# Attention inside a fused layer: rows of the next head group loaded in two parts, and the start of the projections reordered

## The edit

The load of a group's rows, one event at step 7 before, becomes two: key rows at step 1, query rows with slopes and values at step 5. The key rows of group 1 are placed right after those of group 0, and their split, with the high part of the query rows, is done on GpSimd in the last projection block, ahead of the last store of values; the query rows have a staging tile of their own there (the two weight buffers). GpSimd waits for the rows of the group before and only then checks the weight pieces, and splits after them. The values have a semaphore of their own, and ScalarE no longer waits at step 2 for the stored values, since the tile in question lies elsewhere. At the start, the wait on the weights is separate from those on the constants and on m; the weights are split in two column parts; VectorE normalises the first block before it forms the low part of the weights; and the first products begin with the high part of x, those with its low part last.

```diff
--- before.py
+++ after.py
@@ -43,7 +43,7 @@
-LOADS = 7 * GH + 1
+ROWS = 7 * GH
 FIRST_ROWS = 6 * GH
@@ -100,7 +100,7 @@
     eng.dma_start(env["vg"][u][:, 0:ST * GH * VW].rearrange("p (q c) -> p q c", q=QB),
-                  env["vs"][n].rearrange("q p t c -> p q (t c)")).then_inc(env["loaded"][u], 16)
+                  env["vs"][n].rearrange("q p t c -> p q (t c)")).then_inc(env["values_in"][u], 16)
@@ -129,7 +129,7 @@
 P_SLOTS = 3
-LOAD_STEP = 7
+KEYS_STEP, QUERIES_STEP = 1, 5
 LAYER1_PIECES = 2 * D * HID // (P * W_PIECE)
@@ -222,8 +222,10 @@
         out += values
-        if s == LOAD_STEP and n + 1 < GROUPS:
-            out.append(("load", n + 1, None))
+        if s == KEYS_STEP and 0 < n < GROUPS - 1:
+            out.append(("load", n + 1, 0))
+        if s == QUERIES_STEP and n + 1 < GROUPS:
+            out.append(("load", n + 1, 1))
         if n == GROUPS - 2 and s == FLAG_STEP:
@@ -362,10 +364,10 @@
         first_hi = [sb(f"first_hi{r}", [P, S], F32R) for r in range(2)]
-        vt = [sb(f"vt{u}", [P, HG, NT, GH, VW]) for u in range(2)]
         w_raw = sb("w_raw", [P, DC, 3 * D])
         w_lo = sb("w_lo", [P, DC, 3 * D], F32R)
+        vt = [sb(f"vt{u}", [P, HG, NT, GH, VW]) for u in range(2)]
         m_col = sb("m_col", [P, 1])
@@ -385,7 +387,8 @@
         rank_raw = env["raw"][1][:, 0, :].rearrange("p (a k) -> p a k", a=2)
-        w_in = sem("w_in")
+        W_COLS = (slice(0, 2 * D), slice(2 * D, 3 * D))
+        w_in, m_in, consts_in = sem("w_in"), sem("m_in"), sem("consts_in")
         ramp_in = sem("ramp_in")
@@ -415,9 +418,9 @@
             sp.dma_start(xs[0][:, :, :], x_blocks[0]).then_inc(x_first, 16)
-            sp.dma_start(consts[:, :], env["consts_in"]).then_inc(w_in, 16)
+            sp.dma_start(consts[:, :], env["consts_in"]).then_inc(consts_in, 16)
             sp.dma_start(w_raw[:, :, :], w_kqv.rearrange("(c p) n -> p c n", p=P)).then_inc(w_in, 16)
-            sp.dma_start(m_col[:, :], m.rearrange("h a b -> h (a b)").unsqueeze(1).broadcast_to([H, 8, 1])).then_inc(w_in, 16)
+            sp.dma_start(m_col[:, :], m.rearrange("h a b -> h (a b)").unsqueeze(1).broadcast_to([H, 8, 1])).then_inc(m_in, 16)
             sp.dma_start(rank_raw[:, :, :], env["rank_in"]).then_inc(rank_in, 16)
@@ -462,8 +465,13 @@
                     pool.dma_start(xs[u][:, :, :], x_blocks[g + 2]).then_inc(x_in[u], 16)
-            for g in range(BLOCKS - 3, BLOCKS):
+            for g in range(BLOCKS - 3, BLOCKS - 1):
                 store_values(g)
+            pool.wait_ge(x_t, DC * BLOCKS)
+            pool.wait_ge(kq_done, 2 * DC * QB)
+            env["split_rows"](pool, 1, 0)
+            env["split_high"](pool, 1, 1)
+            store_values(BLOCKS - 1)
@@ -516,11 +524,19 @@
+            def weights_lo(k):
+                dve.wait_ge(w_hi_done, k + 1)
+                nc.vector.tensor_tensor(w_lo[:, :, W_COLS[k]], w_raw[:, :, W_COLS[k]], w_hi[:, :, W_COLS[k]].bitcast(F32),
+                                        ALU.subtract).then_inc(w_lo_done, 1)
+
             find_stats(0)
-            dve.wait_ge(w_in, 48)
-            dve.wait_ge(w_hi_done, 1)
-            nc.vector.tensor_tensor(w_lo[:, :, :], w_raw[:, :, :], w_hi[:, :, :].bitcast(F32), ALU.subtract).then_inc(w_lo_done, 1)
             normalise(0)
+            weights_lo(0)
+            for c in range(DC):
+                x_lo(0, c)
+            weights_lo(1)
+            dve.wait_ge(m_in, 16)
+            dve.wait_ge(consts_in, 16)
             nc.vector.tensor_copy(m_hi[:, :], m_col[:, :]).then_inc(m_done, 1)
@@ -530,8 +546,6 @@
             nc.vector.tensor_copy(m_wide[:, :, :], m_b[:, :].unsqueeze(2).broadcast_to([P, QB, TB])).then_inc(m_done, 1)
-            for c in range(DC):
-                x_lo(0, c)
             find_stats(1)
@@ -555,8 +569,9 @@
         def act_program(act):
-            act.wait_ge(w_in, 48)
-            nc.scalar.activation(w_hi[:, :, :], w_raw[:, :, :], ACT.Copy).then_inc(w_hi_done, 1)
+            act.wait_ge(w_in, 16)
+            for cols in W_COLS:
+                nc.scalar.activation(w_hi[:, :, cols], w_raw[:, :, cols], ACT.Copy).then_inc(w_hi_done, 1)
             act.wait_ge(v_ones, 2)
@@ -620,9 +635,16 @@
                 for k in range(DC):
-                    if c == 0:
+                    if c == 0 and g == 0:
+                        pe.wait_ge(w_hi_done, 1)
+                        pe.wait_ge(xh_done, k + 1)
+                    elif c == 0:
                         pe.wait_ge(xl_done, DC * g + k + 1)
-                    for w, xx in ((w_hi, xh), (w_hi, xl), (w_lo, xh)):
+                    for w, xx in ((w_hi, xh), (w_lo, xh), (w_hi, xl)):
+                        if c == 0 and g == 0 and w is w_lo:
+                            pe.wait_ge(w_lo_done, 1)
+                        if c == 0 and g == 0 and xx is xl:
+                            pe.wait_ge(xl_done, k + 1)
                         last = nc.tensor.matmul(ps_kq[c % 2][:, :], w[:, k, c * P:(c + 1) * P], xx[g % 2][:, k, :],
@@ -631,6 +653,8 @@
                     pe.wait_ge(v_done, 2 * g + v)
+                else:
+                    pe.wait_ge(w_lo_done, 2)
                 for j in range(2):
@@ -656,9 +680,9 @@
+            pe.wait_ge(consts_in, 16)
             for c in range(DC):
                 turn(0, c)
-            pe.wait_ge(w_lo_done, 1)
             for g in range(BLOCKS):
@@ -677,7 +701,7 @@
-    return 16 * (LOADS * (n // 2 + 1) if n % 2 else LOADS * (n // 2) + 1)
+    return 16 * ROWS * ((n + 1) // 2)
@@ -735,12 +759,45 @@
-            return env["kq_early"][:, S:].bitcast(F32R) if r == 1 and n > 1 else env["kq_stage"]
+            if r == 0:
+                return env["kq_stage"]
+            return env["kq_early"][:, S:].bitcast(F32R) if n > 1 else env["raw_stage"]
+
+        def parts(n, r):
+
+            b, c, rows = group_rows(n)
+            return env["kq"][b][c][r][rows, :], split_hi(n, r)[rows, :]
+
+        def split_high(pool, n, r):
+
+            part, hi = parts(n, r)
+            nc.gpsimd.tensor_copy(hi, part).then_inc(split_done, 1)
+            pool.wait_ge(split_done, 4 * (n - 1) + 2 * r + 1)
+
+        def split_low(pool, n, r):
+
+            part, hi = parts(n, r)
+            nc.gpsimd.tensor_tensor(part.bitcast(F32R), part, hi.bitcast(F32), ALU.subtract).then_inc(split_done, 1)
+            pool.wait_ge(split_done, 4 * (n - 1) + 2 * r + 2)
+
+        def split_rows(pool, n, r):
+
+            split_high(pool, n, r)
+            split_low(pool, n, r)
+
+        env.update(split_high=split_high, split_rows=split_rows)
         def sp_program(sp):
+            def load_rows(n, r):
+                sp.wait_ge(split_done, 4 * (n - 1) + 2 * r + 1)
+                place_high(sp, env, n, n % 2, r, split_hi(n, r), loaded[n % 2])
+                sp.wait_ge(split_done, 4 * (n - 1) + 2 * r + 2)
+                place_low(sp, env, n, n % 2, r, loaded[n % 2])
+
             values_stored(sp, env)
                 sp.wait_ge(env["first_placed"][g], 16 * FIRST_ROWS)
+            load_rows(1, 0)
             load_ramp(sp, env, 1)
@@ -749,45 +806,31 @@
                 if what == "load":
-                    if n > 1:
+                    if n > 1 and arg == 0:
                         sp.wait_ge(pv_done, len(STEPS) * (n - 1))
-                    load_slopes(sp, env, n, n % 2, loaded[n % 2])
-                    load_values(sp, env, n, n % 2)
-                    for r in range(2):
-                        sp.wait_ge(split_done, 4 * (n - 1) + 2 * r + 1)
-                        place_high(sp, env, n, n % 2, r, split_hi(n, r), loaded[n % 2])
-                        sp.wait_ge(split_done, 4 * (n - 1) + 2 * r + 2)
-                        place_low(sp, env, n, n % 2, r, loaded[n % 2])
+                    if arg:
+                        load_slopes(sp, env, n, n % 2, loaded[n % 2])
+                    load_rows(n, arg)
+                    if arg:
+                        load_values(sp, env, n, n % 2)
                 if what == "cut":
-            def split(n, pieces_done=0):
-
-                if n > 1:
-                    pool.wait_ge(checked, CHECK_STEPS * pieces_done + 1)
-                b, c, rows = group_rows(n)
-                if n > 1:
-                    pool.wait_ge(loaded[(n - 1) % 2], placed(n - 1))
+            def split(n):
                 for r in range(2):
-                    part, hi = env["kq"][b][c][r][rows, :], split_hi(n, r)[rows, :]
-                    if n == 1 and r == 1:
-                        pool.wait_ge(loaded[1], 16 * (4 * GH + 1))
-                    nc.gpsimd.tensor_copy(hi, part).then_inc(split_done, 1)
-                    pool.wait_ge(split_done, 4 * (n - 1) + 2 * r + 1)
-                    nc.gpsimd.tensor_tensor(part.bitcast(F32R), part, hi.bitcast(F32), ALU.subtract).then_inc(split_done, 1)
-                    pool.wait_ge(split_done, 4 * (n - 1) + 2 * r + 2)
+                    split_rows(pool, n, r)
             pieces = check_pieces(env)
```

(25 more changed lines are left out.)

## The computation

```python
# L0_attn_x (2, 2048, 256), W_kqv (256, 768), m (16, 1, 1); ffn weights are ternary, hidden width 1024
def attn(x, W_kqv, m):
    k, q, v = jnp.split(x @ W_kqv, 3, axis=-1)          # then reshaped to (B, S, 16, 16)
    bias = m[None] * rel[None, None]                     # rel[q, k] = k - q
    score = jnp.einsum('bqhd,bkhd->bhqk', q, k) / 16.0 + bias
    score = jnp.where(causal, score, -jnp.inf)
    return jnp.einsum('bhqk,bkhd->bqhd', softmax(score), v).reshape(B, S, D)

def ffn(x):                                              # _tlin(x, w, s) = x @ w.T * s
    h = silu(_tlin(x, w1_w, w1_s)) * _tlin(x, w2_w, w2_s)
    h = gelu(_tlin(h, h1_w, h1_s))
    h = gelu(_tlin(h, h2_w, h2_s))
    return _tlin(h, w3_w, w3_s)

x = x + layernorm(attn(layernorm(x)))
x = x + layernorm(ffn(layernorm(x)))
```

## Baseline

| | us |
|---|---|
| median of three runs | 1621.39 (1618.68 to 1623.14) |
| the profiled execution's own time | 1624.36 |
| its span in the profile | 1622.6 |
| PE busy | 1564.0 (96%) |
| DVE busy | 1084.7 (67%) |
| ACT busy | 877.1 (54%) |
| POOL busy | 395.8 (24%) |

### Profiler output for the unedited kernel

One profiled execution on the slowest core, in us unless ns is written; L12 is line 12 of the kernel. 1 busy time (PEld: TensorE's weight loads), 2 busy tenths in 40 slices (PEclk: granted clock), 3 DMA queues, 4 the chain that ended last, 5 costly groups with the idle time before them and its releaser, 6 DMA issues.

```text
span 1622.6 us, 26347 instructions
## 1 busy us (share of the span) xinstructions
PE 1564.0 (96%) x9888; PEld 1032.4 (64%) x9888; DVE 1084.7 (67%) x2166; ACT 877.1 (54%) x1154; POOL 395.8 (24%) x261
## 2 busy tenths in 40 slices
PE   6999999999999999999999869999999999999997
PEld 5775454554544545445454358888888887888886
DVE  6779897898998989989899263444444344444443
ACT  3436666667677676776667734433434543443332
POOL 2112687865908030020313050000000000000000
PEclk9999999999999999999999989999999999999999
DMA  5425408144171330704510131222111463222221
GB/s 171 115 81 95 90 28 138 41 80 74 40 100 41 54 48 2 99 3 60 120 53 28 53 96 60 78 78 78 67 62 65 168 186 151 78 78 78 78 78 40
DMA packets 65505, 126.94 MB, mean 78 GB/s; under 512 B 8224, under 2 KB 49056, under 8 KB 59184
## 3 DMA queue, kind: packets, MB, share of 16 engines
q1 hardware_dynamic: 58352, 99.68, 25.0%
q0 software_dynamic: 7056, 25.96, 5.3%
HBM read 69.24 MB, written 30.75 MB: 62 GB/s over the span
## 4 chain that ended last, share of the span: by engine, by line
issue 45%; PE 42%; POOL 2%; DMA 2%; SPq 2%; DVE 2%; POOLq 0%; ACT 0%; ACTq 0%
PE ring L292 15%; PE att_ps_o L896 14%; PE att_ps_s L872 8%; PE att_ps_s L875 1%; DVE part_max L312 1%; PE ring L295 1%; DMA wide<-att 1%; POOL fin_h1l L1178 1%; SPq L88 1%; PE ring L882 1%; DMA raw<-in_h 1%; PE qkv_ps_kq L626 1%; POOL wide L1075 1%; PE qkv_ps_v L638 1%; PE ring L304 0%
## 5 line engine op out<-in xcount | busy, mean ns | idle before, releaser
L312 DVE TENSOR_REDUCE part_max<-ring 128x1 f32<-128x512 f32 (+3 forms) x1280 | 696.0, 603 | 85.2 <-PE ring L295 60.8
L821 ACT ACTIVATE att_probs<-att_ps_s 128x1024 f32<-128x1024 f32 (+3 forms) x640 | 544.5, 895 | 253.8 <-PE att_ps_s L875 125.9
L292 PE MATMUL ring<-wide 56*128 56x512 f32 (+3 forms) x640 | 217.1, 448 | 6.5 <-DMA wide<-att 3.9
L292 PE MATMUL ring<-att_ks,att_qs 56*128 56x512 f32 (+3 forms) x640 | 221.3, 444 | 2.1 <-issue 1.7
L1017 PE MATMUL fin_ps<-fin_hh,h1h 128*128 128x512 f32 x512 | 201.5, 394 | 10.7 <-ACT fin_ho L1225 10.7
L1017 PE MATMUL fin_ps<-fin_hl,h1h 128*128 128x512 f32 x512 | 200.4, 391 | 0.0
L1017 PE MATMUL fout_ps<-ah,wide 128*128 128x512 f32 x512 | 199.3, 389 | 0.1
L1017 PE MATMUL fout_ps<-al,wide 128*128 128x512 f32 x512 | 198.4, 388 | 0.0
L292 PEld LDWEIGHTS ring<-att_ks,att_qs 56*128 56x128 f32 x640 | 93.2, 183 | 147.7 <-DVE part_max L312 127.0
L292 PEld LDWEIGHTS ring<-wide 56*128 56x128 f32 x640 | 92.5, 185 | 145.4 <-DVE part_max L312 101.1
L872 PE MATMUL att_ps_s<-att_qs,att_ks 58*128 58x512 f32 (+3 forms) x640 | 159.8, 407 | 3.5 <-ACT att_probs L821 2.5
(11 more groups left out here) (145 smaller groups left out, 2372.9 us busy)
## 6 DMA issues: line engine op xcount, KB each, us to landing
h<-fin_ho SPq DMA_DIRECT2D x16, 1024.0 KB, 3.9
att<-h SPq DMA_DIRECT2D x8, 2048.0 KB, 9.3
raw<-in_h POOLq DMA_DIRECT2D x16, 512.0 KB, 4.7
raw<-in_h2w SPq DMA_DIRECT2D x16, 512.0 KB, 3.9
raw<-in_w POOLq DMA_DIRECT2D x10, 512.0 KB, 4.1
xs<-in_x SPq DMA_DIRECT2D x9, 512.0 KB, 4.6
vs<-qkv_vt POOLq DMA_DIRECT2D x8, 544.0 KB, 4.2
att_ks<-xo_xn SPq DMA_DIRECT2D x32, 128.0 KB
```

Source lines behind the costliest of these rows:

```text
L292: last = nc.tensor.matmul(bank[:, 0:w], env["qs"][n % 2][p][rows, t * P:(t + 1) * P], env["ks"][n % 2][p][rows, c * TB:c * TB + w], start= ...
L312: nc.vector.reduce_max(part_max[:, h, t, c:c + 1], env["ring"][at % RING][:, 0:max_width(t, c)], axis=AX.X).then_inc(env["ring_used"], 1)
L821: nc.scalar.activation(probs[k % P_SLOTS][:, 2 * p:2 * p + 2, skip:TB], ps_s[p][:, :, skip:TB], ACT.Exp).then_inc(exp_done, 1)
```

## Timing with the edit

New time over old: 0.9925, so faster.

The changed kernel takes 1612.2 us (median of 5 runs, 1610.88 to 1616.03), beside 1622.3 us for the kernel before (5 runs): a ratio of 0.9925, with a 95% interval of 0.990 to 0.995, so 8 to 16 us less.

The account below looks back on a forecast made before the run. TensorE was taken to bound projections and attention; 4.2 + 1.8 + 3.9 + 5 = 14.9 us, less about 0.5, gave 1621.4 - 14.4 = 1607.0 us, range 1600 to 1614.

Parts of the forecast that it names:

- Both stalls: In attention, TensorE standing still for the next group's rows at 170 to 175 and 275 to 280 us; both should go.
- the start: First block: normalisation about 3.6 us earlier, first product not waiting for x's low part some 0.6 us; 4.2 us kept.
- the first: Attention, 170 to 175 us: TensorE busy 3.21 of 5 us while waiting for rows; 1.8 us to be gained.
- the second: Attention, 275 to 280 us: TensorE busy 1.08 us; 3.9 us of waiting to go, plus some 5 us at half clock.
- 5 us of half clock: After the stall at 275 to 280 us: 10 us at a clock of 0.50, counted as some 5 us of full-speed work.
- two reasons: Attention row loads: two parts start some 14 and 5 us earlier, and weight fetches no longer share the transfer engines.
- the projections are bound by TensorE from there on: Projections after the first product: TensorE is the limit, so the 4.2 us gained at the start is kept.
- The 0.5 us taken off for splits beside VectorE: Last projection block: a loss of about 0.5 us for the splits that VectorE now meets there.
- The rival, splits late behind five checks: Five-piece groups: late splits hold SyncE and cuts, three stalls of 8.9 us each, 1634 us; slower was given 0.03.
- the 20 us estimated: GpSimd in attention: after up to five checks behind the rows, still about 20 us early for the next split.

## Review

### Why the prediction was right, and where it was not

The forecast was 1607.0 us and the kernel took 1612.2. Both stalls that it counted in attention went, but it put the gain at the start, and with it the sum, too high.

The main cause of the gain: TensorE no longer stops for the rows of group 2 near 275 us. In the kernel before it waited there from 275.3 to 279.2 us and then ran 10 us at half clock; matmul by matmul, the changed kernel gained 8.0 us over that stretch, of 12.7 us between the two profiled executions (medians: 1622.3 to 1612.2 us, ratio 0.990 to 0.995). Below, the lead is how much earlier a matmul starts than the same one in the kernel before.

**The two stops for rows.** The forecast took 1.8 us for the first and 3.9 us of waiting and 5 us of half clock for the second, both to vanish. Both did. The first gave its 1.8 us. The second gave 8.0, so its half clock cost 4.1 us and not 5: the sizing took all 10 us as lost by half. Why less was lost was not tried; a reason may be that other engines limit part of those steps.

**Why they went.** The forecast named two reasons, earlier loads and weight fetches out of the way, and did not weigh them. The runs show a third part, the values' load behind the rows instead of ahead of them, and that neither of the two named was needed while the values stay behind the rows. With both loads back at step 7 alone, the last row was in 4.8 us ahead of its use; with only GpSimd's checks, and so its weight fetches, ahead of the wait for the rows again, 13.8 us; with both, 0.5 us, still without a stop. When slopes and values also went ahead of the rows, TensorE waited again in the traced execution (2.9 us, and half clock after it; 5.9 us in all), though two of that kernel's ten executions were as fast as the changed kernel. The change of the values' place was in the diff and not in the forecast. In the changed kernel the rows have 15.7 us to spare. So the values behind the rows were enough alone, by half a microsecond in one trace; whether either of the other two parts would have without it stays open. Two of the three are about what passes through the transfer engines between the load's first issue and its need: before, 1.57 MB of weights and 0.54 MB of values shared with the rows; after, neither lies in front of them. The third, the earlier steps, gives the load more time.

The Trainium skill, DMA: Bandwidth & Descriptors, "Issuing engines are not separate DMA queues", says that transfers started by any engine end up on the same 16 DMA engines and interleave. The traces agree: GpSimd's fetches, on a queue of their own, took 20.5% of the 16 engines' time from 242 to 280 us, and slowed the rows: with both loads at step 7 and the values behind the rows, the last row landed 25.5 us after the load's first landing without the fetches and 30.2 us with them. With the values in front too it was 35.2 us, and in the kernel before 36.2 us.

**The start: the step that was mis-sized.** The forecast kept 4.2 us, since the projections are bound by TensorE from there on. That was the step that failed: the lead was 4.4 us at the first product, near the forecast, 5.7 us at the end of the first block and 1.9 us in the second. TensorE began earlier and caught up with VectorE: it waited 2.1 us for the second block's normalisation and then ran at half clock to about 23 us. The half clock was not what lost the lead: in three kernels with the same start the clock stayed at 1.00 there, TensorE waited another 1.0 us for the low part of the second block's x, and the lead was 2.0 to 2.1 us all the same. VectorE had itself come forward little: its normalisation of the second block began at 18.77 us and not at 19.64. With that normalisation moved ahead of the operations on m, TensorE waited 2.2 us at the next thing from VectorE and gained nothing; with the operations on m (some 2.1 us) taken out of the whole stretch, the lead became 4.1 us, near the forecast, but the rows of group 0, whose placement waits for m's slopes, then kept TensorE waiting 4.4 us in one piece, half clock followed, the lead fell to -2.3 us, and that kernel took 1620.2 us. So VectorE's queue set the pace of the first 26 us, and m could not simply be put off.

**Terms for trouble.** The 0.5 us taken off for splits beside VectorE in the last projection block did not show: the lead was 2.0 us on either side of it. The rival, splits late behind five checks, did not come about, but its margin was less than half of the 20 us estimated: the high and low parts of group 3's keys were ready at 312.6 us and their placement was issued at 321.9 us, 9.3 us later; for groups 4 and 5, also behind five checks, it was 7.5 and 7.6 us.

**The sum.** Of the 14.4 us forecast, 2.3 were lost at the start and 0.9 in the half clock, and 0.5 need not have been taken off: 11.7 us in this pair of traces, inside the measured 8 to 16; the medians are 10.1 us apart. A further 1.2 us between the two profiled executions were luck of the clock, below.

### What to carry to other kernels

When an engine stops for a load, list everything that passes through the transfer engines between the load's issue and its use, whichever engine issued it, and move behind it what is not needed as early: here the values behind the rows were enough (0.5 us to spare), and the other moves bought slack (4.8 us with the checks behind too, 13.8 us with early steps instead, 15.7 us with all). Look at the margin of every such load, not only of the one that stops: five others were within 0.6 to 3.6 us. A stop of the bounding engine can cost more than its wait, here 8.0 us for 3.9 us, because of the half clock behind it; the stop of 1.8 us, with no half clock behind it, cost 1.8 us. Starting the bounding engine earlier is worth only what its supplier comes earlier at the next block, so read the supplier's queue to the end of the second block before taking credit for the first.

### What the runs showed of the hardware

The granted clock differs between executions at a place where program and waits are the same. At the start of attention, near 120 us, the changed kernel's trace shows 1.00 throughout; the trace of the kernel with steps, checks and values as before, which is the same program up to group 0's step 5, shows 0.50 for 20 us, with TensorE as busy as elsewhere, and lost 6.7 us on the changed kernel by it. The kernel before had a short piece of it, which these windows show:
```profile
120.00:125.00 5.00, 4.70 (x30) 3.44 (x33) 4.97 (x10) 2.77 (x4) 4.87 (x3) 0.78 0.43 147
125.00:130.00 5.00, 4.99 (x41) 2.33 (x35) 3.66 (x7) 2.11 (x4) 1.99 (x1) 0.88 0.77 167
```
At the start it was likewise: behind a wait of 2.10 us at 18 to 20 us the clock of the changed kernel fell to half, and behind one of 2.33 us at the same place, in the kernel with only the steps late, it stayed at 1.00. So one profiled execution cannot be compared with another by its span alone; leads at single matmuls keep the pieces apart.

The profile's clock of 1.00 ahead of about 13 us, too, is not the clock that the first products ran at. In the changed kernel's timeline matmuls of 512 columns start 0.43 us apart there, and 0.23 us apart once it has risen:
```profile
12.49 0.63 PE L648 MATMUL qkv_ps_kq<-qkv_xl,qkv_w_hi 128*128 128x512 f32 x1
...
12.92 0.52 PE L648 MATMUL qkv_ps_kq<-qkv_xh,qkv_w_hi 128*128 128x512 f32 x1
...
14.21 0.39 PE L648 MATMUL qkv_ps_kq<-qkv_xl,qkv_w_hi 128*128 128x512 f32 x1
...
14.44 0.40 PE L648 MATMUL qkv_ps_kq<-qkv_xh,qkv_w_hi 128*128 128x512 f32 x1
```
The Trainium skill, TensorE: Matmul & The Clock Gate, "Wait — 56ns, not 53.3ns?", has 426.7 ns from start to start for 512 columns at 1.2 GHz and 215.7 ns at 2.4 GHz; the trace agrees with the first (0.43 us) and lies a little above the second (0.23 us).
